# Quarters at the end of an eight-core MLP kernel: the last layers' second half split, the output product in column tiles, the last steps on VectorE

## The chip, the cores and the metric

The kernel runs on all 8 cores of one Trainium2 chip. Each core computes 512 of the 4096 rows of the batch with the same program, and nothing is exchanged between cores. The metric is the device time in microseconds of the slowest core, as the median of several runs.

## The reference

```python
oh = one_hot(z, 48).reshape(4096, 48 * 48)
x = oh @ w1.T + b1                      # 512 features
x = relu(_bn(x, g1, be1, m1, v1))
x = x @ w2.T + b2                       # 256 features
x = relu(_bn(x, g2, be2, m2, v2))
for i in range(2):
    r = x
    h = relu(_bn(x @ rw1[i].T + rb1[i], ...))
    h = _bn(h @ rw2[i].T + rb2[i], ...)
    x = relu(h + r)
return (x @ wout.T + bout).reshape(-1)  # one number for each row
```

`_bn` is a batch norm with fixed statistics: a scale and a shift for each feature. All of it is float32.

## The kernel before, in words

Features lie on partitions, the core's 512 rows of the batch on the free axis. The first layer multiplies one-hot columns, built by VectorE, with the weights split in a high and a low part: 144 matmuls of 512 columns into the four banks `fc1_ps`. ScalarE normalises them into `h1`.

From there on the batch is worked in two halves of 256 columns (`parts`, line 152): the first half sums into `even_ps` and `odd_ps` in turn, the second into `fc1_ps[:2]` and `fc1_ps[2:]`. While PE works on one half, the other half's sums are normalised. In each of the two blocks PE does the first layer of both halves (sums to `hid` by `norm_relu`, line 292, on ScalarE), then the second layer of both. VectorE scales a second layer's sums and adds the residual into `presum` (line 420), and ScalarE adds the shift and applies the relu (line 334) into `x[i + 1]`. `layer` (line 241) has the input chunk `k` outside and the output block `m` inside, and waits for each chunk by itself.

The output product (line 284) multiplies `wout`, one column of weights, with the 256 columns of a half, in two calls that sum over `m`. ScalarE adds `bout` (line 341) into `y_row`, and SP stores 256 numbers of each half (line 179), then waits for both stores (line 181). Each engine runs its program in the order in which it is written, and semaphores tie the engines together.

```python
for n, (cols, _, odd) in enumerate(parts):
    for m in range(M2):
        pe.wait_ge(x_ready[BLOCKS], M2 * n + m + 1)
        end = nc.tensor.matmul(odd[0][0:1, cols], wout[:, m:m + 1], ...)
    end.then_inc(y_summed, 1)
```

Of the kernel before, what the change touches and what calls it, by code (L numbers as in the profile page):

```python
# [53 lines left out]
half = TB // PARTS  # L54

# [13 lines left out]
def w_res(i, second):  # L69
    return M1 + (2 * i + second) * M2  # L70


def mlp_kernel(nc, z_t, w1_t, dense_t, bn_vectors, wout_t, bout, y):
    with ExitStack() as ctx:
# [6 lines left out]
        def sem(name):  # L81
# [65 lines left out]
        y_ready = sem("y_ready")  # L147
# [5 lines left out]
                 (slice(half, TB), fc1_ps[:M2], fc1_ps[M2:])]  # L153

# [6 lines left out]
        def _(sp):  # L161
# [33 lines left out]
        def _(pe):  # L195
# [57 lines left out]

            one_w = nc.const_aps.tensor(1.0, [P, P], BF16)
# [18 lines left out]
            for i in range(BLOCKS):  # L273
                for n, (cols, _, odd) in enumerate(parts):
                    layer(odd, cols, w_res(i, 0), x[i], M2, x_ready[i], M2 * n, first_summed[i])
                for n, (cols, even, _) in enumerate(parts):
                    layer(even, cols, w_res(i, 1), hid[i], M2, hid_ready[i], M2 * n,
                          second_summed[i])
            pe.wait_ge(wout_in, 16)
            for n, (cols, _, odd) in enumerate(parts):  # L280
                for m in range(M2):

                    pe.wait_ge(x_ready[BLOCKS], M2 * n + m + 1)
                    end = nc.tensor.matmul(odd[0][0:1, cols], wout[:, m:m + 1],  # L284
                                           x[BLOCKS][:, m, cols], start=(m == 0),
                                           stop=(m == M2 - 1))
                end.then_inc(y_summed, 1)

        @block.scalar
        def _(act):  # L290
# [31 lines left out]
            for i in range(BLOCKS):  # L322
# [6 lines left out]
                for n, (cols, _, _) in enumerate(parts):  # L329
                    for m in range(M2):  # L330

# [4 lines left out]
                                             ).then_inc(x_ready[i + 1], 1)  # L336
            act.wait_ge(bout_in, 16)
            for n, (cols, _, odd) in enumerate(parts):

                act.wait_ge(y_summed, n + 1)  # L340
                nc.scalar.activation(y_row[:, cols], odd[0][0:1, cols], ACT.Identity,  # L341
                                     bias=bout_sb[:, 0:1]).then_inc(y_ready, 1)

        @block.vector
        def _(dve):
# [68 lines left out]
            for i in range(BLOCKS):  # L414
                for n, (cols, even, _) in enumerate(parts):
# [55 lines left out]
```

## Time and profile before

| what | value |
|---|---|
| time, median of 3 runs | 65.51 us (65.42 to 65.73) |
| the profiled execution's own time | 65.31 us |
| its span, slowest core (of 62.7 to 63.4) | 63.4 us |
| PE busy | 60.2 us, 95% of the span |
| DVE busy / ACT busy | 30.0 us (47%) / 26.3 us (41%) |
| DMA, mean over the span | 102 GB/s, nearly all in the first third |

The span reaches from the first to the last instruction of the slowest core; the time also holds what lies around the program. PE is TensorE's matmuls, PEld its weight loads, DVE is VectorE, ACT ScalarE, SPq the queue of SyncE, which issues the DMAs. A call of a float32 matmul shows as two records, each with a weight load ahead of it, so a dense layer of one half, four calls, is 8 records.

### The profile page before, as it was taken

How to read it: one execution, taken by the hardware profiler on the slowest of the kernel's cores; microseconds unless marked ns; L12 is line 12 of the kernel's file. 1: busy time of each engine (PE TensorE's matmuls, PEld its weight loads, DVE VectorE, ACT ScalarE, POOL GpSimd, SP SyncE). 2: the span in 40 equal slices, each digit the busy share in tenths (PEclk: the TensorE clock that was granted, in tenths of full speed). 3: DMA queues.
4: the chain of work that ended last, by engine and by line, in shares of the span. 5: the costliest groups of instructions: out<-in, count | busy, mean ns of one | idle time of the engine just before them, and what ended most of it. 6: DMA issues, size and time to landing. Idle time of an engine off the chain costs nothing.

```text
span 63.4 us, 724 instructions; the slowest of 8 cores (62.7 to 63.4 us)
## 1 busy us (share of the span) xinstructions
PE 60.2 (95%) x259; PEld 46.9 (74%) x259; DVE 30.0 (47%) x61; ACT 26.3 (41%) x50; POOL 1.3 (2%) x7
## 2 busy tenths in 40 slices
PE   5979999999999999999999999999999999999960
PEld 1226688888888888888888888888888888888410
DVE  3339599999999999997300000000000145005500
ACT  5312486196595500001000666050455455664570
POOL 6200000000000000000000000000000000000000
PEclk9999999999999999999999999999999999999999
DMA  0795899999999960000000000000000000000000
GB/s 0 142 147 190 294 385 364 279 345 298 329 336 354 325 269 0 0 10 0 0 0 0 0 0 0 0 0 0 0 0 10 0 0 0 0 0 0 0 0 1
DMA packets 1801, 6.47 MB, mean 102 GB/s; under 512 B 468, under 2 KB 470, under 8 KB 1670
## 3 DMA queue, kind: packets, MB, share of 16 engines
q1 hardware_dynamic: 1798, 6.43, 33.0%
q8 instruction: 2, 0.03, 0.2%
q14 instruction: 1, 0.01, 0.0%
HBM read 6.43 MB, written 0.00 MB: 101 GB/s over the span
## 4 chain that ended last, share of the span: by engine, by line
PE 91%; DMA 4%; ACT 1%; DVE 1%; issue 0%
PE fc_ps L198 52%; PE fc_ps L246 16%; PE even_ps L246 11%; PE odd_ps L246 5%; DMA z_rows<-z_t 4%; PE even_ps L261 2%; PE odd_ps L284 2%; PE fc_ps L284 1%; ACT y_row L341 1%; DVE z_exact L404 1%; PE odd_ps L261 1%; PE odd_ps L203 1%
## 5 line engine op out<-in xcount | busy, mean ns | idle before, releaser
L198 PE MATMUL fc_ps<-onehot,w_hi 128*128 128x512 f32 x72 | 21.5, 394 | 0.0
L198 PE MATMUL fc_ps<-onehot,w_lo 128*128 128x512 f32 x72 | 21.4, 392 | 0.0
L198 PEld LDWEIGHTS fc_ps<-onehot,w_hi 128*128 128x128 f32 x72 | 13.4, 188 | 3.3 <-issue 0.3
L198 PEld LDWEIGHTS fc_ps<-onehot,w_lo 128*128 128x128 f32 x72 | 13.4, 188 | 3.1 <-DVE w_lo L361 0.2
L420 DVE SCALAR_TENSOR_TENSOR presum<-even_ps,bn_scale,x 128x256 f32<-128x256 f32 x4 | 1.8, 484 | 24.1 <-PE even_ps L246 24.1
L361 DVE TENSOR_TENSOR w_lo<-w_raw,w_hi 128x512 fp32r<-128x512 f32 (+1 forms) x21 | 12.4, 603 | 0.7 <-ACT w_hi L302 0.7
L306 ACT ACTIVATE w_hi<-w_raw 128x512 fp32r<-128x512 f32 x15 | 8.5, 623 | 4.3 <-DMA w_raw<-w_t 4.2
L353 DVE TENSOR_SCALAR onehot<-even_ps,cats 128x512 fp32r<-128x512 f32 x12 | 8.9, 743 | 0.8 <-PE even_ps L261 0.8
L292 ACT ACTIVATE h<-fc_ps,bn_shift,bn_scale 128x512 f32<-128x512 f32 x4 | 3.1, 778 | 7.8 <-PE fc_ps L198 7.8
L334 ACT ACTIVATE x<-presum,bn_shift 128x256 f32<-128x256 f32 x8 | 3.8, 508 | 4.0 <-DVE presum L420 4.0
L353 DVE TENSOR_SCALAR onehot<-odd_ps,cats 128x512 fp32r<-128x512 f32 x6 | 4.4, 738 | 0.0
L302 ACT ACTIVATE w_hi<-w_raw 128x256 fp32r<-128x256 f32 x6 | 2.2, 409 | 4.3 <-DMA w_raw<-w_t 4.3
L246 PE MATMUL odd_ps<-x,dense_w 128*128 128x256 f32 x16 | 3.8, 379 | 0.0
L246 PE MATMUL fc_ps<-hid,dense_w 128*128 128x256 f32 x16 | 3.8, 379 | 0.0
L246 PE MATMUL fc_ps<-x,dense_w 128*128 128x256 f32 x16 | 3.8, 379 | 0.0
L246 PE MATMUL even_ps<-hid,dense_w 128*128 128x256 f32 x16 | 3.8, 379 | 0.0
L246 PE MATMUL fc_ps<-h,dense_w 128*128 128x256 f32 x16 | 3.6, 379 | 0.0
L246 PE MATMUL even_ps<-h,dense_w 128*128 128x256 f32 x16 | 3.6, 379 | 0.0
L257 PE MATMUL odd_ps<-const-bfloat16-1.0 128*128 128x512 bf16 x6 | 2.7, 623 | 0.8 <-PEq L464 0.8
L246 PEld LDWEIGHTS even_ps<-h,dense_w 128*128 128x128 f32 x16 | 3.0, 190 | 0.4
L246 PEld LDWEIGHTS odd_ps<-x,dense_w 128*128 128x128 f32 x16 | 3.0, 190 | 0.4
L246 PEld LDWEIGHTS fc_ps<-hid,dense_w 128*128 128x128 f32 x16 | 3.0, 190 | 0.4
(45 smaller groups left out, 31.1 us busy)
## 6 DMA issues: line engine op xcount, KB each, us to landing
w_raw<-w_t SPq DMA_DIRECT2D x4, 768.0 KB, 11.9
dense_w<-dense_t SPq DMA_DIRECT2D x1, 1536.0 KB, 17.0
w_raw<-w_t SPq DMA_DIRECT2D x4, 256.0 KB, 5.6
w_raw<-w_t SPq DMA_DIRECT2D x1, 512.0 KB, 7.1
z_rows<-z_t SPq DMA_DIRECT2D x1, 96.0 KB, 2.5
vectors<-bn_vectors SPq DMA_DIRECT2D x1, 35.0 KB, 14.1
y<-y_row SPq DMA_DIRECT2D x2, 1.0 KB
wout<-wout_t SPq DMA_DIRECT2D x1, 1.0 KB, 13.6
```

Source lines behind the costliest of these rows:

```text
L198: return nc.tensor.matmul(fc1_ps[m][:, :], w[:, k, cols], onehot[:, k % SLOTS, :], start=first, stop=last)
L246: last = nc.tensor.matmul(out_ps[m][:, cols], dense_w[:, w_chunk + k, m * P:(m + 1) * P], src[:, k, cols], start=(k == 0), stop=(k == k_ch ...
L257: nc.tensor.matmul(odd_ps[1][:, :], one_w, one_rows, start=True, stop=True)
L261: nc.tensor.matmul(z_ps[g][:, :], pick[:, g, :, :].rearrange("n c g -> n (c g)"), z_exact[:, :], start=True, stop=True).then_inc(z_spread, 1)
L284: end = nc.tensor.matmul(odd[0][0:1, cols], wout[:, m:m + 1], x[BLOCKS][:, m, cols], start=(m == 0), stop=(m == M2 - 1))
L292: return nc.scalar.activation(out, sums, ACT.Relu, bias=bn_shift[:, col:col + 1], scale=bn_scale[:, col:col + 1])
L302: nc.scalar.activation(w1_hi[:, k, cols], w1_raw[:, k, cols], ACT.Copy).then_inc(w1_hi_ready, 1)
L306: nc.scalar.activation(w1_hi[:, k, :], w1_raw[:, k, :], ACT.Copy).then_inc(w1_hi_ready, 1)
L334: nc.scalar.activation(x[i + 1][:, m, cols], presum[i][:, m, cols], ACT.Relu, bias=bn_shift[:, col:col + 1]).then_inc(x_ready[i + 1], 1)
L353: nc.vector.tensor_scalar(onehot[:, k % SLOTS, :], z_ps[g][:, :], cats[:, cg:cg + 1], None, ALU.is_equal).then_inc(onehot_ready, 1)
L361: nc.vector.tensor_tensor(w1_lo[:, k, cols], w1_raw[:, k, cols], w1_hi[:, k, cols].bitcast(F32), ALU.subtract).then_inc(w1_lo_ready, 1)
L420: nc.vector.scalar_tensor_tensor(presum[i][:, m, cols], even[m][:, cols], bn_scale[:, col:col + 1], x[i][:, m, cols], ALU.mult, ALU.add).t ...
```

## The change

The last block's second layer takes its second half as two quarters of 128 columns (`tail_parts`): the third quarter sums into `fc1_ps[:2]`, the fourth into `odd_ps`. A new `layer_by_block` has the output block `m` outside, so that one block's sum is done after two of the four calls; it waits for all input chunks at its start. The output product is made by quarters of 128 columns, 8 calls instead of 4: the first quarter's sum goes to partition 0 and the second's to partition 32 of the same bank, the third's to partition 0 of `fc1_ps[3]`, the fourth's to partition 32 of `even_ps[0]`. The calls of the first two quarters alternate. VectorE makes the relu of the fourth quarter's second block (before, ScalarE made all of them) and the evictions of the first and fourth quarter; ScalarE those of the second and third. SP stores three quarters in one DMA when their evictions are done; ScalarE waits for the fourth quarter's eviction and issues its store from its own queue.

```diff
+quarter = half // 2
+Y_ROW = 32
...
+        tail_parts = [(slice(0, half), even_ps), (slice(half, half + quarter), fc1_ps[:M2]),
+                      (slice(half + quarter, TB), odd_ps)]
+        quarters = [slice(i * quarter, (i + 1) * quarter) for i in range(4)]
+        y_out = [fc1_ps[2][0:1, quarters[0]], fc1_ps[2][Y_ROW:Y_ROW + 1, quarters[1]],
+                 fc1_ps[3][0:1, quarters[2]],
+                 even_ps[0][Y_ROW:Y_ROW + 1, quarters[3]]]
...
-            for n, (cols, _, _) in enumerate(parts):
-                sp.wait_ge(y_ready, n + 1)
-                sp.dma_start(y[:, cols], y_row[:, cols]).then_inc(y_stored, 16)
-            sp.wait_ge(y_stored, 16 * PARTS)
+            sp.wait_ge(y_early_ready, 3)
+            early = slice(0, half + quarter)
+            sp.dma_start(y[:, early], y_row[:, early]).then_inc(y_stored, 16)
+            sp.wait_ge(y_stored, 16 * 2)
...
+            def layer_by_block(out_ps, cols, w_chunk, src, k_chunks, src_ready, before, summed):
+                pe.wait_ge(src_ready, before + k_chunks)
+                for m in range(M2):
+                    for k in range(k_chunks):
+                        last = nc.tensor.matmul(out_ps[m][:, cols],
+                                                dense_w[:, w_chunk + k, m * P:(m + 1) * P],
+                                                src[:, k, cols], start=(k == 0),
+                                                stop=(k == k_chunks - 1))
+                    last.then_inc(summed, 1)
+            def y_product(q, m):
+                return nc.tensor.matmul(y_out[q], wout[:, m:m + 1], x[BLOCKS][:, m, quarters[q]],
+                                        start=(m == 0), stop=(m == M2 - 1))
...
+            end = BLOCKS - 1
+            cols, sums = tail_parts[0]
+            layer(sums, cols, w_res(end, 1), hid[end], M2, hid_ready[end], 0, second_summed[end])
+            for cols, sums in tail_parts[1:]:
+                layer_by_block(sums, cols, w_res(end, 1), hid[end], M2, hid_ready[end], M2,
+                               second_summed[end])
...
+            for m in range(M2):
+                pe.wait_ge(x_ready[BLOCKS], m + 1)
+                for q in (0, 1):
+                    last = y_product(q, m)
+            last.then_inc(y_summed, 1)
+            for m in range(M2):
+                pe.wait_ge(x_ready[BLOCKS], M2 + m + 1)
+                last = y_product(2, m)
+            last.then_inc(y_summed, 1)
+            pe.wait_ge(x_ready[BLOCKS], 2 * M2 + 1)
+            y_product(3, 0)
+            pe.wait_ge(x_end_ready, 1)
+            y_product(3, 1).then_inc(y_summed, 1)
...
+                        if i == BLOCKS - 1 and n == len(tail_parts) - 1 and m == M2 - 1:
+                            continue
...
+            for q in (1, 2):
+                act.wait_ge(y_summed, q)
+                nc.scalar.activation(y_row[:, quarters[q]], y_out[q], ACT.Identity,
+                                     bias=bout_sb[:, 0:1]).then_inc(y_early_ready, 1)
+            act.wait_ge(y_late_ready, 1)
+            act.dma_start(y[:, quarters[3]], y_row[:, quarters[3]]).then_inc(y_stored, 16)
...
+            dve.wait_ge(presum_ready[BLOCKS - 1], len(tail_parts) * M2)
+            nc.vector.tensor_scalar(x[BLOCKS][:, M2 - 1, cols], presum[BLOCKS - 1][:, M2 - 1, cols],
+                                    bn_shift[:, col:col + 1], 0.0, ALU.add, ALU.max
+                                    ).then_inc(x_end_ready, 1)
+            dve.wait_ge(bout_in, 16)
+            dve.wait_ge(y_summed, 1)
+            nc.vector.tensor_scalar(y_row[:, quarters[0]], y_out[0], bout_sb[:, 0:1], None,
+                                    ALU.add).then_inc(y_early_ready, 1)
+            dve.wait_ge(y_summed, 3)
+            nc.vector.tensor_scalar(y_row[:, quarters[3]], y_out[3], bout_sb[:, 0:1], None,
+                                    ALU.add).then_inc(y_late_ready, 1)
```

PE's program from the last block's second layer to its end, before (tiles are named without their numbers: `fc_ps` is any of `fc1_ps`):

```order
L246 MATMUL fc_ps<-hid,dense_w 128x256 [waits hid1_ready]
L246 MATMUL fc_ps<-hid,dense_w 128x256
L246 MATMUL fc_ps<-hid,dense_w 128x256 [waits hid1_ready]
L246 MATMUL fc_ps<-hid,dense_w 128x256
L284 MATMUL odd_ps<-x,wout 1x256 [waits x2_ready,wout_in]
L284 MATMUL odd_ps<-x,wout 1x256 [waits x2_ready]
L284 MATMUL fc_ps<-x,wout 1x256 [waits x2_ready] x2
L74 UNCONDITIONAL_BRANCH
```

And the same stretch now:

```order
L273 MATMUL fc_ps<-hid,dense_w 128x128 [waits hid1_ready]
L273 MATMUL fc_ps<-hid,dense_w 128x128 x3
L273 MATMUL odd_ps<-hid,dense_w 128x128 [waits hid1_ready]
L273 MATMUL odd_ps<-hid,dense_w 128x128 x3
L280 MATMUL fc_ps<-x,wout 1x128 [waits x2_ready,wout_in]
L280 MATMUL fc_ps<-x,wout 1x128
L280 MATMUL fc_ps<-x,wout 1x128 [waits x2_ready]
L280 MATMUL fc_ps<-x,wout 1x128
L280 MATMUL fc_ps<-x,wout 1x128 [waits x2_ready] x2
L280 MATMUL even_ps<-x,wout 1x128 [waits x2_ready]
L280 MATMUL even_ps<-x,wout 1x128 [waits x_end_ready]
L78 UNCONDITIONAL_BRANCH
```

The four calls of 256 columns on `hid` (L246) became two groups of four of 128 (L273) into different banks, each group with one wait at its start, and the four product calls (L284) became eight (L280), the last with a wait of its own for VectorE's relu.

The end of VectorE's program in the last block, now (before, it ended with the four `presum` operations of 128x256):

```order
L474 SCALAR_TENSOR_TENSOR presum<-even_ps,bn_scale,x 128x256 [waits second_summed1] x2
L474 SCALAR_TENSOR_TENSOR presum<-fc_ps,bn_scale,x 128x128 [waits second_summed1] x2
L474 SCALAR_TENSOR_TENSOR presum<-odd_ps,bn_scale,x 128x128 [waits second_summed1] x2
L480 TENSOR_SCALAR x<-presum,bn_shift 128x128 [waits presum1_ready]
L485 TENSOR_SCALAR y_row<-fc_ps,bout_sb 1x128 [waits y_summed,bout_in]
L488 TENSOR_SCALAR y_row<-even_ps,bout_sb 1x128 [waits y_summed]
```

Behind the four additions of 128 columns stand three operations that were on ScalarE: one relu, and the evictions of the first and the fourth quarter.

The end of ScalarE's program, now:

```order
L383 ACTIVATE x<-presum,bn_shift 128x256 [waits presum1_ready] x2
L383 ACTIVATE x<-presum,bn_shift 128x128 [waits presum1_ready] x3
L391 ACTIVATE y_row<-fc_ps,bout_sb 1x128 [waits y_summed,bout_in]
L391 ACTIVATE y_row<-fc_ps,bout_sb 1x128 [waits y_summed]
L395 DMA y<-y_row 1x128 [waits y_late_ready]
```

Before, four relus of 128x256 and two evictions of 1x256 stood here; the store is new on this engine's queue and stood as the second of two on SP's.

## Rows read from the trace of the kernel before

**Rows 1.** The page: head, PE's busy time, the chain that ended last.
```profile
span 63.4 us, 724 instructions; the slowest of 8 cores (62.7 to 63.4 us)
...
PE 60.2 (95%) x259; PEld 46.9 (74%) x259; DVE 30.0 (47%) x61; ACT 26.3 (41%) x50; POOL 1.3 (2%) x7
...
PE 91%; DMA 4%; ACT 1%; DVE 1%; issue 0%
```
**Rows 2.** The chain in order of time: start us, length us, what.
```profile
0.74 2.55 DMA z_rows<-z_t
...
56.09 1.73 PE even_ps L246 x8
57.81 1.73 PE fc_ps L246 x8
59.54 0.95 PE odd_ps L284 x4
60.49 0.88 PE fc_ps L284 x4
61.37 0.02 issue
61.40 0.47 ACT y_row L341
```
**Rows 3.** Busy time by stretch; behind POOL the granted clock (PEclk).
```profile
54.00:57.00 3.00, 3.00 (x15) 2.64 (x14) 0.00 (x0) 2.01 (x4) 0.00 (x0) 1.00 0.00 0
57.00:60.00 3.00, 3.00 (x15) 2.15 (x14) 1.77 (x4) 1.27 (x3) 0.00 (x0) 1.00 0.00 0
60.00:61.00 1.00, 1.00 (x7) 0.33 (x4) 0.06 (x1) 1.00 (x3) 0.00 (x0) 1.00 0.00 0
```
**Rows 4.** Timeline from 57 us: start, length, engine, line, operation, records, [idle before].
```profile
57.65 1.89 PE L246 MATMUL fc_ps<-hid,dense_w 128*128 128x256 f32 x8
...
59.47 0.52 PEld L284 LDWEIGHTS odd_ps<-x,wout 128*1 128x1 f32 x4 [0.33 <-issue]
59.47 1.02 PE L284 MATMUL odd_ps<-x,wout 128*1 128x256 f32 x4
...
60.33 1.03 PE L284 MATMUL fc_ps<-x,wout 128*1 128x256 f32 x4
...
61.08 1.06 SPq L179 DMA_DIRECT2D y<-y_row  x2
61.40 0.47 ACT L341 ACTIVATE y_row<-fc_ps,bout_sb 1x256 f32<-1x256 f32 x1 [0.34 <-PE fc_ps L284]
```
**Rows 5.** Records by tile: ns min/median/max, first and last start us.
```profile
L246 PEld LDWEIGHTS fc_ps<-x,dense_w x16: 190/190/190, 47.1 to 55.5; 128*128 128x128 f32 x16
L246 PE MATMUL fc_ps<-x,dense_w x16: 379/379/379, 47.3 to 55.7; 128*128 128x256 f32 x16
...
L284 PEld LDWEIGHTS fc_ps<-x,wout x4: 79/82/84, 60.2 to 60.8; 128*1 128x1 f32 x4
L284 PE MATMUL fc_ps<-x,wout x4: 379/379/379, 60.3 to 61.0; 128*1 128x256 f32 x4
```
**Rows 6.** Timeline of weight loads: after a stall near 7.4 us; beside 57.65.
```profile
7.40 0.19 PEld L198 LDWEIGHTS fc_ps<-onehot,w_hi 128*128 128x128 f32 x1 [0.34 <-issue]
7.40 0.30 PEld L198 LDWEIGHTS fc_ps<-onehot,w_hi 128*128 128x128 f32 x2 [0.34 <-issue]
...
57.44 0.41 PEld L246 LDWEIGHTS fc_ps<-hid,dense_w 128*128 128x128 f32 x2
57.65 0.38 PE L246 MATMUL fc_ps<-hid,dense_w 128*128 128x256 f32 x1
```
**Rows 7.** Groups by line and shape: busy us, mean ns of one, idle before.
```profile
L353 DVE TENSOR_SCALAR onehot<-even_ps,cats 128x512 fp32r<-128x512 f32 x12 | 8.9, 743 | 0.8 <-PE even_ps L261 0.8
...
L334 ACT ACTIVATE x<-presum,bn_shift 128x256 f32<-128x256 f32 x8 | 3.8, 508 | 4.0 <-DVE presum L420 4.0
...
L420 DVE SCALAR_TENSOR_TENSOR presum<-fc_ps,bn_scale,x 128x256 f32<-128x256 f32 x4 | 1.8, 484 | 1.6 <-PE fc_ps L246 1.6
...
L341 ACT ACTIVATE y_row<-fc_ps,bout_sb 1x256 f32<-1x256 f32 x1 | 0.5, 465 | 0.3 <-PE fc_ps L284 0.3
```
**Rows 8.** The stores' issue on SP's queue, and SP's longest waits: us, times, longest.
```profile
L179 SPq DMA_DIRECT2D y<-y_row x2: 259/262/264, 61.1 to 61.9; - x2
...
SPq L74 <- DMA y<-y_row: 0.9, 1, 0.9
```
**Rows 9.** Timeline of VectorE: two steps of the small chain, each waiting for the last.
```profile
29.50 0.17 DVE L383 TENSOR_SCALAR bn_tmp<-bn_tmp 128x14 f32<-128x14 f32 x1
29.71 0.18 DVE L384 TENSOR_TENSOR bn_tmp<-bn_tmp 128x14 f32<-128x14 f32 x1
```

More of the change, by code:

```diff
@@ L146, in mlp_kernel @@
         y_summed = sem("y_summed")
-        y_ready = sem("y_ready")
+        x_end_ready = sem("x_end_ready")
+        y_early_ready = sem("y_early_ready")
+        y_late_ready = sem("y_late_ready")
         y_stored = sem("y_stored")
@@ L275, in _ @@
                     layer(odd, cols, w_res(i, 0), x[i], M2, x_ready[i], M2 * n, first_summed[i])
-                for n, (cols, even, _) in enumerate(parts):
-                    layer(even, cols, w_res(i, 1), hid[i], M2, hid_ready[i], M2 * n,
-                          second_summed[i])
-            pe.wait_ge(wout_in, 16)
[L280 to L287, printed above, removed]
+                if i < BLOCKS - 1:
+                    for n, (cols, even, _) in enumerate(parts):
+                        layer(even, cols, w_res(i, 1), hid[i], M2, hid_ready[i], M2 * n,
+                              second_summed[i])
+            end = BLOCKS - 1
[4 more added lines that the diff above has]
+                               second_summed[end])
+            pe.wait_ge(wout_in, 16)
+            for m in range(M2):
[11 more added lines that the diff above has]
+            y_product(3, 1).then_inc(y_summed, 1)
         @block.scalar
@@ L328, in _ @@
                                   bn_res(i, 0) + m).then_inc(hid_ready[i], 1)
-                for n, (cols, _, _) in enumerate(parts):
+                for n, cols in enumerate([part[0] for part in
+                                          (parts if i < BLOCKS - 1 else tail_parts)]):
                     for m in range(M2):
+                        if i == BLOCKS - 1 and n == len(tail_parts) - 1 and m == M2 - 1:
+                            continue
                         act.wait_ge(presum_ready[i], M2 * n + m + 1)
@@ L337, in _ @@
             act.wait_ge(bout_in, 16)
[L338 to L342, printed above, removed]
+            for q in (1, 2):
[4 more added lines that the diff above has]
+            act.dma_start(y[:, quarters[3]], y_row[:, quarters[3]]).then_inc(y_stored, 16)
         @block.vector
@@ L414, in _ @@
             for i in range(BLOCKS):
-                for n, (cols, even, _) in enumerate(parts):
+                for n, (cols, sums) in enumerate([part[:2] for part in
+                                                  (parts if i < BLOCKS - 1 else tail_parts)]):
                     for m in range(M2):
@@ L419, in _ @@
                         col = bn_res(i, 1) + m
-                        nc.vector.scalar_tensor_tensor(presum[i][:, m, cols], even[m][:, cols],
+                        nc.vector.scalar_tensor_tensor(presum[i][:, m, cols], sums[m][:, cols],
                                                        bn_scale[:, col:col + 1], x[i][:, m, cols],
```

## The prediction

> **What bounds the kernel now.** I read the page first, then the chain of waits, then the timeline of the last 6 us. On the page the reader is to see that TensorE is busy for 95% of the span and that the chain that ended last lies on it for 91% [rows 1]. The chain in order of time shows where it leaves TensorE: from the last hidden layer on it runs through four blocks of PE without a break, then through one ScalarE eviction of 0.47 us and out [rows 2]. So at the end nothing but PE's own stream and the way out behind it sets the time; VectorE and ScalarE are idle in places, but they are in time. The granted clock is 1.00 in every stretch of the end, the level of 2.4 GHz [rows 3], so no duration below needs scaling. The profiled execution took 65.31 us, of which 63.4 are its span; the sum is made against it. It stands 0.20 us under the median of 65.51, so I apply the difference to the median.
>
> The timeline gives the end of before [rows 4]. The second half's last dense matmuls start at 57.65 and take 1.89 us for 8 records (4 calls, two records each). A record lasts 0.379 [rows 5], so 7 steps lie in 1.51 us: one record each 0.216 us. Ninth place would be 57.65 + 8 x 0.216 = 59.38, but the first product with the one-column weights starts at 59.47: **0.09 us are lost where the shape of the weights changes** (its load waited for "issue", not for data). Eight product records follow, again 0.216 apart, the last ending 60.33 + 1.03 = 61.36. ScalarE starts at 61.40 (0.04 later), ends at 61.87, and the store is issued at about 61.89, since the two issues of 0.26 end at 62.14. From the issue to the end of the span is a fixed 1.5 us. All I need is when the last store is issued.
>
> **The quarters of the last dense layer.** 4 calls of 256 columns become 8 of 128: 16 records instead of 8, half as long, but each with its own weight load of 128 columns. Half the stream is 0.108. The load's record is 0.190 long and starts when the matmul before it starts [rows 5, 6]. If the next matmul had to wait for its end, a slot would be 0.19. Another row says it need not: after a stall a load starts at 7.40 and lasts to 7.59; the two loads there cover 0.30 in all, so the second, also 0.19 long, starts at 7.51. A load starts as the matmul ahead of it begins to stream, so that matmul streamed 0.11 after its own load began, with the load's record still open [rows 6]. A one-column load has a record of 82 ns [rows 5], and 190 - 82 = 108 is the same figure again. I take 0.11 a slot and keep 0.19 as the upper end. Sixteen slots are 1.76 against 1.73, so this part costs 0.03: the first product can start at 57.65 + 1.76 + 0.09 = 59.50 instead of 59.47.
> By the Trainium skill, "TensorE: Matmul & The Clock Gate", section "LDWEIGHTS (loading the stationary operand)", a load takes its columns divided by 1.2 per ns, an estimate of 107 ns here, whatever the rows. That speaks against ever getting less than about 0.11 for narrow matmuls, and by it the sum would be the one above; the trace agrees (190 - 82 = 108).
>
> **The output product.** 4 calls of 256 columns become 8 of 128: 16 records. One after another these are 15 slots of 0.11 to the last start, 59.50 + 1.65 = 61.15, against 60.98 before. But the calls of the first two quarters alternate between output rows 0 and 32, and the fourth quarter lies in row 32 again. These calls use one column of weights, yet a record takes exactly as long as one with 128 columns [rows 5], so the rest of the array is unused. If neighbours on different rows stream at once, the last record of one call goes beside the first of the next: in the order q0, q1, q0, q1, q2, q2, q3, q3 the row changes five times, so 5 slots are saved, and the last record starts 10 slots in: 59.50 + 1.10 = 60.60. No row shows two matmuls at once; bounds for a pair are 0.00 and 0.11 between their starts, or 0.11 + 0.09 if each change of row costs what the change of shape costs. I take the lower end, since the row nearest in kind, a weight load beside a running matmul, starts with it and lies beside it for 0.19 of 0.216 [rows 5, 6], and since a one-column load holds up nothing: the first product's load and matmul both start at 59.47 [rows 4].
> By the Trainium skill, "TensorE: Matmul & The Clock Gate", section "The mechanism", matmuls on different column tiles start about 4 ns apart; by that the pairs cost 5 x 0.004 = 0.02 us more, an estimate. No run here shows it yet.
>
> **The way out.** A record shrinks by its 0.108 of stream to 0.27, so the last ends at 60.87. The last eviction moves from ScalarE with 256 elements (0.465) to VectorE with 128. VectorE reading PSUM takes 484 ns for 256 columns and 742 for 512 [rows 7], about 1.0 ns a column, so 0.355 for 128; I take 0.35. 60.87 + 0.04 + 0.35 + 0.02 = 61.28 for the issue, against 61.89: **0.61 us less**. The store is now issued by ScalarE's queue. No row has a store from there; the nearest is SP's, 0.26 for the issue and 0.9 of waiting after it [rows 8], which I take. The upper end is the first transfer on a queue in this trace, z_rows: 2.55 from issue to landing [rows 2] against about 1.2, but with 96 KB, so up to 1.4 worse; the lower end is 0.1 better.
>
> **What lies beside it.** Last dense record: starts 57.65 + 15 x 0.11 = 59.30, ends 59.57; VectorE adds until 59.96; its relu starts 0.04 later (a wait on itself costs the 0.21 to 0.17 gap of the small chain [rows 9]) and takes 0.17 (14 columns) to 0.29 (128 at 1.0 ns), so 60.29, and PE has it at 60.34. PE comes to it in slot 9, 60.49: hidden, by 0.15. ScalarE's three relus of 128 take about 0.40 each (508 for 256, less 0.11); the last ends near 59.96 and PE wants it in slot 7, 60.27. The first-quarter eviction on VectorE waits for PE until 60.21 and ends at 60.6, before the last one is due at 60.91; behind that wait only the last eviction is queued. ScalarE evicts the second and third quarter by 60.94; SP's store of three quarters, which waits for that, is issued at 60.96 and lands before the other. Behind ScalarE's wait for the last eviction stands only its store. If PE went faster than I say, VectorE's relu would be next: 0.15 more and the rest is gone.
>
> Forecast: 65.51 - 0.61 = **64.90 us**, own range 64.75 to 65.15 (slot 0.11 to 0.12, issue 0.1 better to 0.2 worse).
>
> **Rivals.**
> *The products run one after another.* For it: no row shows two at once, and records of one tile are never closer than 0.216. Last start 61.15, end 61.42, issue 61.83: 0.06 less, 65.45. Chance 0.28.
> *Each change of output row costs the 0.09 of a change of shape.* Five changes, 0.45, on top of the serial order: 65.51 - 0.06 + 0.45 = 65.90, slower. For it: that gap of 0.09 exists [rows 4]; against it: the shape is the same here, only the row differs. The Trainium skill, "TensorEngine Tiling (Array Packing)", section "Key Properties", says a change of tiling mode drains TensorE, but not a mere change of tile; by it the switch of 0.09 is paid once, and the trace shows that one. Chance 0.09.
> *The weight load becomes the bound.* Slots of 0.19 in the quarters: 16 x 0.08 = 1.28 more, 65.51 - 0.61 + 1.28 = 66.18, slower. It wins back the whole gain from a slot of 0.148. For it: the load's record is longer than the new stream; against it: rows 6. Chance 0.07.
> *ScalarE's store is slow*, by 0.4 or more: about 65.35. Chance 0.06.
>
> **How the numbers follow.** Forecast 0.50. A measurement here can tell about 0.5%, 0.33 us: faster means below 65.18, slower above 65.84. Faster: the forecast with all but 0.02 of its own spread, 0.48. Slower: the second and the third rival, 0.16. Between: serial, the slow store and that 0.02, together 0.36. The range runs from 64.75 to 65.75: it holds the forecast, the serial case with its slot up to 0.12, and the slow store, and leaves out 0.16 to 0.2.
>
> **What would show it.** Right: the quarters' matmul records 0.11 apart; product records of neighbouring calls starting within a few ns of each other where the output row changes, and a product stage of about 1.1 us; last record about 0.27; VectorE's last eviction near 0.35; span near 62.8. Wrong: quarter records 0.19 apart; product records all 0.11 apart (serial) or 0.2 at each change of row; PE waiting for VectorE's relu; more than 1.6 us from ScalarE's issue to the end.

## The result and the profile after

The changed kernel takes **65.01 us** (median of 6 runs) against 65.59 of the kernel before in the same comparison: ratio 0.9874, 95% [0.9825, 0.9923]. A second comparison gave 64.89 against 66.04, ratio 0.9835 [0.9789, 0.988], just under the 0.985 to 0.992 that was expected of it. The forecast was 64.90. The medians are of all runs, while the ratios, and the mean spans below, leave out the few that fell in a slower state, such as one of the six (66.71), so a ratio is not quite the quotient of the two medians.

The profiled execution took 65.28 us and its slowest core's span is 63.5, where before had 65.31 and 63.4 [rows 1]. So these two executions alone would show no gain. The heads of the page and the chain tell why:

```profile
span 63.5 us, 763 instructions; the slowest of 8 cores (61.9 to 63.5 us)
...
PE 60.7 (96%) x275; PEld 48.5 (76%) x275; DVE 31.4 (49%) x66; ACT 26.2 (41%) x51; POOL 1.3 (2%) x7
...
PE 96%; DVE 1%; issue 0%
```

The chain in order of time, after, its slowest core (3):

```profile
5.21 34.36 PE fc_ps L213 x144
...
58.57 0.89 PE fc_ps L273 x8
59.46 0.89 PE odd_ps L273 x8
...
61.54 0.34 DVE y_row L488
```

The same view of core 0 of that execution, then of the slowest core before:

```profile
4.72 33.25 PE fc_ps L213 x144
```
```profile
5.65 33.17 PE fc_ps L198 x144
```

The first layer's 144 matmuls, which the change doesn't touch, took 34.36 us on core 3 and 33.25 on core 0 of one execution. That scatter of 1.1 us is larger than the change, and it lies some 19 us ahead of the lines that changed; what causes it stays open. So the change is read from the **end stage**, worked out for every core from its own records: from the first record of the second half's last dense matmuls to the end of the core's span. Before it is 5.73 to 5.79 us (median 5.76) on the eight cores, after 5.07 to 5.11 (5.08): **0.68 less by the medians, 0.66 to 0.69 on each core**, and in the second comparison the changed kernel has 5.06 to 5.11 again. 0.68 is 1.0% of the time. That lies inside the first interval (0.8 to 1.8%) and under the second (1.2 to 2.1%). In that comparison the spans of all cores are 0.73 shorter on average (63.30 to 62.57), near the 0.68, but the slowest core's is 0.87 shorter, and the time outside the span fell by another 0.17. Why that part fell is not shown.

The timeline of the end, after, core 3 (the rows of before are [rows 4]):

```profile
58.41 1.05 PE L273 MATMUL fc_ps<-hid,dense_w 128*128 128x128 f32 x8
...
59.30 1.06 PE L273 MATMUL odd_ps<-hid,dense_w 128*128 128x128 f32 x8
...
60.28 0.71 PE L280 MATMUL fc_ps<-x,wout 128*1 128x128 f32 x9
60.78 0.29 DVE L480 TENSOR_SCALAR x<-presum,bn_shift 128x128 f32<-128x128 f32 x1
...
60.78 0.27 PE L280 MATMUL even_ps<-x,wout 128*1 128x128 f32 x1
60.83 0.27 PE L280 MATMUL fc_ps<-x,wout 128*1 128x128 f32 x1
...
60.89 0.27 PE L280 MATMUL even_ps<-x,wout 128*1 128x128 f32 x1
60.94 0.38 PE L280 MATMUL fc_ps<-x,wout 128*1 128x128 f32 x2
...
61.12 0.38 PE L280 MATMUL even_ps<-x,wout 128*1 128x128 f32 x2
61.54 0.34 DVE L488 TENSOR_SCALAR y_row<-even_ps,bout_sb 1x128 f32<-1x128 f32 x1 [0.19 <-PE even_ps L280]
61.76 0.26 SPq L194 DMA_DIRECT2D y<-y_row  x1
61.91 0.46 ACTq L395 DMA_DIRECT2D y<-y_row  x1
```

Records by tile, after, core 3 (ns min/median/max, first and last start), which answer to [rows 5]:

```profile
L273 PEld LDWEIGHTS odd_ps<-hid,dense_w x8: 192/192/192, 59.2 to 60.0; 128*128 128x128 f32 x8
L273 PE MATMUL odd_ps<-hid,dense_w x8: 275/275/275, 59.3 to 60.1; 128*128 128x128 f32 x8
...
L280 PE MATMUL fc_ps<-x,wout x12: 270/272/273, 60.3 to 61.0; 128*1 128x128 f32 x12
```

The granted clock is 1.00 here as it was in [rows 3], the level of 2.4 GHz (60 to 61 us, behind POOL):

```profile
60.00:61.00 1.00, 1.00 (x17) 0.77 (x16) 0.87 (x3) 0.69 (x3) 0.00 (x0) 1.00 0.00 0
```

What to see. The 16 dense records come in two groups of eight that start 0.89 us apart, a slot of 0.11 for each, although a weight load's record is 0.19. The product rows say more. Nine records of `fc_ps` lie in 0.71 us; one lasts 0.27, so their eight steps take 0.44, where one after another at 0.11 they would take 0.88. Two narrower windows of that view, core 3, cut the row so that the pairs are seen:

```profile
60.28 0.28 PE L280 MATMUL fc_ps<-x,wout 128*1 128x128 f32 x2
...
60.28 0.39 PE L280 MATMUL fc_ps<-x,wout 128*1 128x128 f32 x4
```

Two records start within 0.01 us of each other (0.006), the next two 0.11 later. And the `even_ps` records, the fourth quarter's in row 32, start at 60.78 and 60.89, *between* `fc_ps` records of the third quarter in row 0 (60.83, 60.94), though every call of the third quarter stands ahead of them in PE's program. That is not the pairing of neighbours that the prediction assumed.

From the start of the end stage, core 1 before against core 3 after, the 0.68 splits so (us; the parts add to 0.69 by rounding):

| part | before | after | difference | predicted |
|---|---|---|---|---|
| to the first product record | 1.82 | 1.88 | +0.06 | +0.03 |
| first to last product record | 1.51 | 0.94 | -0.56 | -0.41 |
| the last record | 0.38 | 0.27 | -0.11 | -0.11 |
| its end to the store's issue | 0.53 | 0.41 | -0.12 | -0.12 |
| issue to the end | 1.55 | 1.59 | +0.04 | 0 |

### The profile page after: what moved, and what is told of

It reads as the page before. It is cut to its first block, busy times and chain, and to the rows that moved or that the text cites. A ratio compares the mean times of both kernels' runs of the same rounds, so it can differ in the third digit from the quotient of the medians.

```text
span 63.5 us, 763 instructions; the slowest of 8 cores (61.9 to 63.5 us)
## 1 busy us (share of the span) xinstructions
PE 60.7 (96%) x275; PEld 48.5 (76%) x275; DVE 31.4 (49%) x66; ACT 26.2 (41%) x51; POOL 1.3 (2%) x7
## 4 chain that ended last, share of the span: by engine, by line
PE 96%; DVE 1%; issue 0%
PE fc_ps L213 54%; PE fc_ps L261 14%; PE even_ps L261 11%; PE odd_ps L261 5%; PE odd_ps L286 4%; PE odd_ps L273 1%; PE fc_ps L273 1%; PE even_ps L290 1%; PE fc_ps L280 1%; PE odd_ps L218 1%; PE odd_ps L290 1%; DVE y_row L488 1%; PE even_ps L280 1%
## 5 line engine op out<-in xcount | busy, mean ns | idle before, releaser
L213 PE MATMUL fc_ps<-onehot,w_hi 128*128 128x512 f32 x72 | 22.3, 406 | 0.0
L213 PE MATMUL fc_ps<-onehot,w_lo 128*128 128x512 f32 x72 | 22.1, 404 | 0.0
L213 PEld LDWEIGHTS fc_ps<-onehot,w_hi 128*128 128x128 f32 x72 | 13.9, 195 | 3.3
L213 PEld LDWEIGHTS fc_ps<-onehot,w_lo 128*128 128x128 f32 x72 | 13.9, 193 | 3.3
L383 ACT ACTIVATE x<-presum,bn_shift 128x256 f32<-128x256 f32 (+1 forms) x9 | 3.9, 471 | 3.3 <-DVE presum L474 3.2
L261 PEld LDWEIGHTS fc_ps<-h,dense_w 128*128 128x128 f32 x16 | 3.0, 190 | 0.4
L261 PEld LDWEIGHTS fc_ps<-x,dense_w 128*128 128x128 f32 x16 | 3.0, 190 | 0.4
```

Source lines behind the costliest of these rows:

```text
L213: return nc.tensor.matmul(fc1_ps[m][:, :], w[:, k, cols], onehot[:, k % SLOTS, :], start=first, stop=last)
L261: last = nc.tensor.matmul(out_ps[m][:, cols], dense_w[:, w_chunk + k, m * P:(m + 1) * P], src[:, k, cols], start=(k == 0), stop=(k == k_ch ...
L383: nc.scalar.activation(x[i + 1][:, m, cols], presum[i][:, m, cols], ACT.Relu, bias=bn_shift[:, col:col + 1]).then_inc(x_ready[i + 1], 1)
```

## The experiments

Two theories were on trial. **Theory A**: TensorE behaves as if it kept a queue for each output row; a call waits for the one ahead in its own row and for its data, not for calls on other rows, and what ends the product stage is the relu of the fourth quarter, from VectorE. **The rival**: PE keeps its program's order and only neighbours on different rows pair up. Beside them stand the terms of the sum: the slot of 0.11, the 0.09 at the change of shape, VectorE's part, and the store by ScalarE. All kernels are edits of the changed one and are judged by the end stage (median over the eight cores; after has 5.08, with 0.944 from the first to the last product record). "Issue to end" differs by 0.05 between even and odd cores; odd ones are compared.

### All outputs in one row

```diff
-        y_out = [fc1_ps[2][0:1, quarters[0]], fc1_ps[2][Y_ROW:Y_ROW + 1, quarters[1]],
-                 fc1_ps[3][0:1, quarters[2]],
-                 even_ps[0][Y_ROW:Y_ROW + 1, quarters[3]]]
+        y_out = [fc1_ps[2][0:1, quarters[0]], fc1_ps[3][0:1, quarters[1]],
+                 even_ps[1][0:1, quarters[2]], even_ps[0][0:1, quarters[3]]]
```

> All four quarters' products go to output row 0, each in its own bank; nothing else differs from the changed kernel. Measured by two lengths of its trace: the product stage (start of the first product record to start of the last, 0.94 us in the changed kernel: 60.28 to 61.23) and the end stage (first record of the third quarter's dense matmuls to the end of the span, 5.07 to 5.11 on the eight cores of the changed kernel). Theory: products run side by side because their output rows lie in different groups of the array; with one row all 16 follow each other 0.109 apart, so the product stage is 15 x 0.109 = 1.64 and the end stage 5.09 + 0.69 = 5.78. Rival: one-column weights are enough for products to run side by side, or the saving came from the shorter records; then the product stage stays near 0.94 and the end stage near 5.09.

Measured: 5.70, products 1.635. Its timeline (core 5):

```profile
59.67 1.03 PE L280 MATMUL fc_ps<-x,wout 128*1 128x128 f32 x8
...
60.54 1.04 PE L280 MATMUL even_ps<-x,wout 128*1 128x128 f32 x8
```

Sixteen records now lie end to end, 0.109 apart: 0.69 more in the products, of which the stores, now 0.42 apart, give back 0.05 on odd cores and 0.08 on even ones (below). The row of the output alone is worth 0.62. What is left of the gain, 5.76 - 5.70 = 0.06, is what the prediction gave for its serial rival.

### The first two quarters one after the other

```diff
-            for m in range(M2):
-                pe.wait_ge(x_ready[BLOCKS], m + 1)
-                for q in (0, 1):
-                    last = y_product(q, m)
-            last.then_inc(y_summed, 1)
+            for q in (0, 1):
+                for m in range(M2):
+                    pe.wait_ge(x_ready[BLOCKS], m + 1)
+                    last = y_product(q, m)
+                last.then_inc(y_summed, 1)
```

(The later waits on `y_summed` count one more.)

> The first quarter's two product calls are written ahead of the second quarter's two, so rows 0 and 32 no longer alternate; each quarter's sum has a semaphore step of its own. Theory A, from the trace of the changed kernel, where records of row 32 start between earlier calls' records of row 0: the two rows run as queues of their own, ahead of program order, so the order does not matter and the product stage stays at 0.94 and the end stage at 5.09. Theory B, that of the prediction: matmuls start in program order and only neighbours on different rows pair up; then the last start lies 12 slots of 0.109 in, the product stage is 1.31 and the end stage 5.46.

Measured: products 0.944, end stage 5.13. Its timeline (core 3):

```profile
61.69 0.71 PE L280 MATMUL fc_ps<-x,wout 128*1 128x128 f32 x9
...
62.19 0.27 PE L280 MATMUL even_ps<-x,wout 128*1 128x128 f32 x1
...
63.22 0.26 SPq L194 DMA_DIRECT2D y<-y_row  x1
63.31 0.47 ACTq L394 DMA_DIRECT2D y<-y_row  x1
```

Nine records in 0.71 us once more, though the two rows no longer alternate in the program: the second quarter's calls run beside the first quarter's, four records further up. The rival falls, theory A stands. The alternation is worth nothing in the products. The 0.05 at the end is not PE's: ScalarE's store is issued 0.10 behind SP's here instead of 0.15, and takes 1.64 from issue to end instead of 1.59.

### The fourth quarter's dense layer in pieces of 64 columns

```diff
+            for m in range(M2):
+                for piece in range(2):
+                    cols = slice(half + quarter + piece * (quarter // 2),
+                                 half + quarter + (piece + 1) * (quarter // 2))
+                    for k in range(M2):
+                        last = nc.tensor.matmul(odd_ps[m][:, cols], ...)
+                last.then_inc(second_summed[end], 1)
```

> The fourth quarter's dense matmuls are made in pieces of 64 columns: 16 records instead of 8, with half the columns each and a weight load of 128 columns for each. Theory: a record's slot cannot go under the 0.11 that its weight load takes to stream in, so the 16 records take 16 x 0.11 = 1.76 instead of 0.89 and the end stage becomes 5.09 + 0.88 = 5.97. Rival: the slot is set by the columns that stream (0.056 each), so the 16 records take 0.9 and the end stage stays near 5.09. A third, that the load's whole record of 0.19 bounds a slot once the stream is short: 3.0 and an end stage of 7.2.

Measured: 5.92. Its timeline (core 7):

```profile
59.37 1.87 PEld L321 LDWEIGHTS odd_ps<-hid,dense_w 128*128 128x128 f32 x16
59.48 1.90 PE L321 MATMUL odd_ps<-hid,dense_w 128*128 128x64 f32 x16
```

two narrower windows of it, which hold the first record and the first two:

```profile
59.48 0.22 PE L321 MATMUL odd_ps<-hid,dense_w 128*128 128x64 f32 x1
...
59.48 0.33 PE L321 MATMUL odd_ps<-hid,dense_w 128*128 128x64 f32 x2
```

and its records by tile:

```profile
L321 PE MATMUL odd_ps<-hid,dense_w x16: 222/275/275, 59.5 to 61.1; 128*128 128x64 f32 x16
```

Half the columns, the same slot: 16 records in 1.90 us, less one record of 0.28, is 15 steps of 0.11. The first record, whose load ran beside a matmul of 128 columns, lasts 0.22, and the second starts 0.058 after it (0.33 less 0.275), so 64 columns by themselves take about 0.06, and matmuls can start that close. The other 15 records last 0.275 and start 0.11 apart, as do the weight loads (16 in 1.87 us, each 0.19 long, so 0.112 apart); the longer record reads as one that holds a wait for its load. So it is the weight load that costs 0.11, and 128 columns, which stream in 0.109 a record in the run with one row, is the width at which load and stream are equal; narrower gives nothing back.

### The end in halves, the rest as changed

The second half's dense layer and all products are made in pieces of 256 columns again; rows 0 and 32, VectorE's relu and last eviction, and ScalarE's store stay.

```diff
-        tail_parts = [(slice(0, half), even_ps), (slice(half, half + quarter), fc1_ps[:M2]),
-                      (slice(half + quarter, TB), odd_ps)]
+        tail_parts = [(slice(0, half), even_ps), (slice(half, TB), fc1_ps[:M2])]
+        halves = [slice(0, half), slice(half, TB)]
...
+        y_out = [fc1_ps[2][0:1, halves[0]], even_ps[0][Y_ROW:Y_ROW + 1, halves[1]]]
```

> No quarters: the second half stays one part of 256 columns, but its sums are made block by block, its product goes to row 32, and VectorE makes its last relu and its eviction, ScalarE its store, as in the changed kernel. Theory: most of the gain is the shorter chain behind the last dense matmul, in which every link handles 128 columns instead of 256. With 256 the links are: dense until 1.89 after the stage's start, 0.04, addition 0.48, 0.03, relu 0.42, 0.05, two records with the last starting 0.22 later and lasting 0.38, 0.04, eviction 0.48, 0.03, then 1.59 from the store's issue: an end stage of 5.65, against 5.09 with quarters and 5.73 to 5.79 before. Rival: the column tiles and the engines bring the gain, the quarters nothing: 5.1 to 5.2.

Measured: 5.60, products 1.251. Its timeline (core 3):

```profile
61.41 0.35 DVE L467 TENSOR_SCALAR x<-presum,bn_shift 128x256 f32<-128x256 f32 x1
...
61.82 0.59 PE L277 MATMUL even_ps<-x,wout 128*1 128x256 f32 x2
```

Of the 0.68, 0.52 need the quarters; rows, VectorE and ScalarE's queue without them make 0.16. The rows say why: VectorE's relu ends at 61.76 and PE starts its last call at 61.82; the record ahead of it in row 32 had started at 61.33, where a step of 256 columns is 0.22. Rows and quarters pay together far more than apart: in one row the quarters leave 0.06, in halves the two rows wait for the relu and leave 0.16. The last eviction is short because of its 128 columns, not because of the engine: VectorE takes 0.475 for 256 here, ScalarE 0.465 in the kernel before, and for 128 the changed kernel has 0.34 on VectorE and 0.36 on ScalarE. What VectorE gives is a free engine, since ScalarE's eviction of the third quarter lasts until 61.74 in the changed kernel and the last one starts at 61.54; no run leaves the last eviction on ScalarE.

### The last relu back on ScalarE

```diff
-                        if i == BLOCKS - 1 and n == len(tail_parts) - 1 and m == M2 - 1:
-                            continue
...
-            pe.wait_ge(x_end_ready, 1)
+            pe.wait_ge(x_ready[BLOCKS], 2 * M2 + 2)
```

(VectorE's relu is taken out.)

> The relu of the fourth quarter's second block goes back to ScalarE; nothing else differs from the changed kernel. Theory: VectorE's addition and relu, not TensorE's stream, set when the last product starts (in the changed kernel its load begins 0.05 after the relu's end). ScalarE takes 0.40 for such a relu against 0.29 on VectorE and starts it as soon, so the end stage grows by 0.115 to 5.20. Rival, as the prediction had it: the relu is hidden behind TensorE's products by 0.15, so 0.115 more changes nothing: 5.09.

Measured: 5.29, products 1.056. Its timeline (core 6):

```profile
62.56 0.74 ACT L389 ACTIVATE y_row<-fc_ps,bout_sb 1x128 f32<-1x128 f32 x2
62.58 0.09 PEld L280 LDWEIGHTS even_ps<-x,wout 128*1 128x1 f32 x2 [0.21 <-ACT x L381]
...
63.33 0.26 SPq L194 DMA_DIRECT2D y<-y_row  x1
63.38 0.54 ACTq L393 DMA_DIRECT2D y<-y_row  x1
```

PE's last call waits for ScalarE's relu, 0.11 later than for VectorE's: the last relu is on the path. The other 0.10, which was not expected, is the store: ScalarE's two evictions start only when its relus are done, so SP's store comes late, ScalarE's is issued 0.05 behind it, and its issue to end grows from 1.59 to 1.69 (odd cores).

### The third and fourth quarter with the chunk outside

The quarters' dense layers are made by `layer` instead of `layer_by_block`, so both blocks of a quarter end together.

```diff
             for cols, sums in tail_parts[1:]:
-                layer_by_block(sums, cols, w_res(end, 1), hid[end], M2, hid_ready[end], M2,
+                layer(sums, cols, w_res(end, 1), hid[end], M2, hid_ready[end], M2,
```

> The quarters' dense matmuls go back to the order with the input chunk outside, so that both blocks' sums are done at the end of their eight records instead of one after four. Theory: VectorE's addition for the first block then starts 0.22 later and is still running when the second block's sum is done; the second addition starts about 0.08 later, and since VectorE's chain sets the end, the end stage becomes 5.17. Rival: the order of the blocks is hidden behind the products: 5.09.

Measured: 5.13, products 1.050. Its timeline (core 4):

```profile
60.27 0.40 ACT L383 ACTIVATE x<-presum,bn_shift 128x128 f32<-128x128 f32 x1 [0.20 <-DVE presum L474]
...
60.73 0.27 PE L280 MATMUL even_ps<-x,wout 128*1 128x128 f32 x1
...
61.48 0.26 SPq L194 DMA_DIRECT2D y<-y_row  x1
61.73 0.50 ACTq L395 DMA_DIRECT2D y<-y_row  x1
```

Now the fourth quarter's first block is late: ScalarE's relu ends at 60.67, and PE's first call of that quarter starts at 60.73. Its four records then follow each other in row 32, and the last call starts when the row is free, at 60.94, behind VectorE's relu, which ended at 60.82. So what comes late is the first block's relu, on ScalarE, and not VectorE's second addition, as was expected. The products take 0.105 more. Half of it comes back at the end, where the stores are 0.25 apart and issue to end is 1.54 (odd cores).

### The product with 128 weight columns

PE multiplies with 128 columns of `dense_w` in place of the single column of `wout`, into whole banks, one for each quarter: the same calls, but not the output product of the reference.

```diff
-                return nc.tensor.matmul(y_out[q], wout[:, m:m + 1], x[BLOCKS][:, m, quarters[q]],
+                return nc.tensor.matmul(y_wide[q], dense_w[:, m, 0:P], x[BLOCKS][:, m, quarters[q]],
```

> The product's one column of weights is replaced by 128 columns of the dense weights (the output product is thus another one, and 128 output rows are written of which row 0 is used), one bank for each quarter. Theory: the 0.09 ahead of the first product is the change of the weights' shape, so it goes away: first product 0.11 after the last dense record's start instead of 0.20; and wide products cannot run side by side, so the product stage is 15 x 0.112 = 1.68 and the end stage 5.09 - 0.09 + 0.74 = 5.74. Rival: the gap belongs to the waits at that place (for the relu's result and the loaded weights) and stays at 0.20: 5.83.

Measured: 5.66, products 1.675. Its timeline (core 5):

```profile
59.30 1.06 PE L273 MATMUL odd_ps<-hid,dense_w 128*128 128x128 f32 x8
60.19 1.06 PE L280 MATMUL fc_ps<-x,dense_w 128*128 128x128 f32 x8
```

With the shape unchanged the first product starts 0.89 after the dense records' first, exactly eight slots: the gap from the last dense start to it is 0.111, where it is 0.205 with one-column weights. So the 0.09 belongs to the change of the weights' shape, and is paid once. With all 128 columns in use no two records start together: they are serial, 0.112 apart. The end stage is 0.08 under the expected one, since the stores, 0.43 apart, give back what they do with one row.

### One store of all 512 numbers, by SP

```diff
             sp.wait_ge(y_early_ready, 3)
-            early = slice(0, half + quarter)
-            sp.dma_start(y[:, early], y_row[:, early]).then_inc(y_stored, 16)
+            sp.wait_ge(y_late_ready, 1)
+            sp.dma_start(y[:, :], y_row[:, :]).then_inc(y_stored, 16)
...
-            act.wait_ge(y_late_ready, 1)
-            act.dma_start(y[:, quarters[3]], y_row[:, quarters[3]]).then_inc(y_stored, 16)
```

> One store of all 512 numbers by SyncE when all four evictions are done, instead of three quarters by SyncE and the last by ScalarE. Theory: ScalarE's issue of a store takes 0.46 to 0.50 against SyncE's 0.26, and only a part of that shows at the end; from issue to the end of the span it is 1.59 with ScalarE on the slowest core against 1.55 with SyncE before, so the end stage falls by 0.04 to 5.05, and the time stays the same as the changed kernel's within what can be measured, 0.8 to 1.3% under before. Rival: a longer store, or one that waits for both, costs more than ScalarE's queue: end stage 5.15 or more.

Measured: 5.14, 65.28 us against 66.00, ratio 0.9886 [0.9847, 0.9925]. Its timeline (core 1):

```profile
61.41 0.34 DVE L485 TENSOR_SCALAR y_row<-even_ps,bout_sb 1x128 f32<-1x128 f32 x1 [0.19 <-PE even_ps L280]
61.84 0.26 SPq L194 DMA_DIRECT2D y<-y_row  x1
```

The expectation missed. SP issues 0.09 after the eviction's end (61.75), ScalarE in the changed kernel 0.03 after it (61.88 to 61.91), and SP's store of 512 numbers then takes 1.60, no less than ScalarE's 1.59, where SP's of 256 took 1.55 before (odd cores). Whether the size makes that 0.05, and why SP comes later behind these two waits, was not settled.

### Both stores by SP

```diff
             sp.dma_start(y[:, early], y_row[:, early]).then_inc(y_stored, 16)
+            sp.wait_ge(y_late_ready, 1)
+            sp.dma_start(y[:, quarters[3]], y_row[:, quarters[3]]).then_inc(y_stored, 16)
```

(ScalarE's store is taken out.)

> Both stores are issued by SyncE, three quarters and then one, as the changed kernel splits them; ScalarE issues none. Theory: SyncE is still issuing the first store (0.26 from 61.76) when the last eviction is done at 61.88, so the second issue waits until 62.03, 0.12 later than ScalarE's at 61.91, and the end stage grows from 5.08 to 5.16. Rival: ScalarE's slower issue eats the 0.12, and the end stage stays within 0.03 of 5.08.

Measured: 5.21 (5.13 to 5.28), products 0.944. Its timeline (core 1):

```profile
61.80 0.34 DVE L488 TENSOR_SCALAR y_row<-even_ps,bout_sb 1x128 f32<-1x128 f32 x1 [0.19 <-PE even_ps L283]
62.03 0.26 SPq L194 DMA_DIRECT2D y<-y_row  x1
62.34 0.34 SPq L197 DMA_DIRECT2D y<-y_row  x1
```

The eviction is done at 62.14, but SP's queue is busy with the first store until 62.29 and issues the last at 62.34, 0.20 after the eviction, where ScalarE needs 0.03. That is 0.16 to 0.17 later on every core. By the medians, issuing the last store from ScalarE is worth 0.12, where 0.08 was expected. But the two kinds of core differ: on even cores 0.06, since SP's store then takes 1.47 to the end against 1.56, and on odd cores 0.18, where SP's second issue lasts 0.34 and the store takes 1.61 against 1.59.

### Two and two quarters in a store

```diff
-            sp.wait_ge(y_early_ready, 3)
-            early = slice(0, half + quarter)
+            sp.wait_ge(y_early_ready, 2)
+            early = slice(0, half)
...
-            act.wait_ge(y_late_ready, 1)
-            act.dma_start(y[:, quarters[3]], y_row[:, quarters[3]]).then_inc(y_stored, 16)
+            act.wait_ge(y_late_ready, 2)
+            act.dma_start(y[:, half:TB], y_row[:, half:TB]).then_inc(y_stored, 16)
```

(ScalarE's eviction of the third quarter counts on `y_late_ready`.)

> SyncE stores the first two quarters as soon as their two evictions are done, ScalarE the last two; nothing else differs from the changed kernel. Theory, from the traces so far: two stores' completions come at least 0.16 apart, and SyncE's store of three quarters is issued only 0.15 ahead of ScalarE's, so ScalarE's is held up by about 0.05 (issue to end of span 1.56 to 1.59; 1.49 to 1.54 where 0.25 or more lay between the issues). With two and two, SyncE's issue lies over 0.4 ahead: issue to end 1.49 to 1.54, end stage 5.03 (5.01 to 5.05 by core) against 5.08. In the time that is under 0.1%, which cannot be told from the changed kernel. Rival: the 0.05 belongs to ScalarE's queue itself, whose issue takes 0.46; then the end stage stays at 5.08.

Measured: 5.04, products 0.944, 65.27 us against 66.04, ratio 0.9864 [0.9808, 0.9919]. Its timeline (core 3):

```profile
61.05 0.26 SPq L194 DMA_DIRECT2D y<-y_row  x1
...
61.58 0.45 ACTq L395 DMA_DIRECT2D y<-y_row  x1
```

SP's store is now 0.53 ahead, and ScalarE's takes 1.56 with twice the bytes. Over the runs in which ScalarE issues the last store, odd cores:

| ScalarE's store issued behind SP's by | 0.05 | 0.10 | 0.15 (after) | 0.25 | 0.42 | 0.53 (twice the bytes) | 0.63 (twice the bytes) |
|---|---|---|---|---|---|---|---|
| its issue to the end | 1.69 | 1.64 | 1.59 | 1.54 | 1.54 | 1.56 | 1.56 |

Two stores too close hold up the later one, by 0.05 in the changed kernel.

### Four rows

As the last, and the third quarter's output goes to row 64, the fourth's to row 96.

```diff
-                 fc1_ps[3][0:1, quarters[2]],
-                 even_ps[0][Y_ROW:Y_ROW + 1, quarters[3]]]
+                 fc1_ps[3][2 * Y_ROW:2 * Y_ROW + 1, quarters[2]],
+                 even_ps[0][3 * Y_ROW:3 * Y_ROW + 1, quarters[3]]]
```

> As with two and two stores, and the four quarters' products go to rows 0, 32, 64 and 96, each row group with one quarter. Theory: the third quarter no longer waits behind the first in row 0, so its records start 0.4 earlier, but the end is set by VectorE's addition and relu of the fourth quarter, so the end stage stays at that of two and two stores, 5.03. Rival: four streams at once slow each other or TensorE takes only two at a time; then the product stage is longer than 0.94 and the end stage with it.

Measured: 5.04, products 0.943, 65.17 us against 66.04, ratio 0.9862 [0.9815, 0.991]. Its timeline (core 7):

```profile
59.71 0.62 PE L280 MATMUL fc_ps<-x,wout 128*1 128x128 f32 x12
...
60.54 0.09 PEld L280 LDWEIGHTS even_ps<-x,wout 128*1 128x1 f32 x2 [0.25 <-DVE x L480]
```

Three rows run side by side: 12 records in 0.62 us instead of 0.71 for nine. But the weight loads then pause for 0.25 until VectorE's relu is there, and the last record starts as before. PE has time to spare in the product stage, and the end of it is VectorE's. The fourth row's records start only at 60.21, behind ScalarE's relu, so four rows at once are not seen. Neither this kernel nor the last can be told from the changed one in time: in their comparison the changed kernel had 0.9835 [0.9789, 0.988].

## Why the prediction was right, and where not

Direction and time came out as forecast: 64.90 against 65.01, and a gain of 0.61 against 0.68 in the end stage. By its own steps:

- **The quarters' slot, 0.11: right**, 0.1115 measured, and the load's record of 0.19 is no bound on it. The rival with slots of 0.19 fell. The reading of [rows 6] behind it was an inference: that matmul's own record starts at 7.43, 0.03 and not 0.11 after its load, but is 0.07 longer than the next (0.47 against 0.40). That 0.11 is the load's price is shown by the pieces of 64 columns, whose loads keep 0.112 apart while a record of that width can follow another after 0.058. The first product came 0.03 later than forecast, since 16 slots are 1.784 and not 1.76.
- **0.09 at the change of shape, paid once: right**; it went away with weights of 128 columns. The rival in which each change of row costs it fell too: rows overlap, and the four rows cost nothing more.
- **The output product: right that rows stream side by side, wrong in how.** The step that failed is "in the order q0, q1, q0, q1, q2, q2, q3, q3 the row changes five times, so 5 slots are saved". PE does not keep that order across rows. Two rows with eight records each need 7 steps of 0.109, 0.76, not 10 of 0.11. The stage took 0.94, the other 0.18 being two waits in row 32: its fourth record started at 60.61, so the row was free at 60.72, and the fourth quarter's first call started at 60.78, behind ScalarE's relu; it was free again at 61.00, and the last call started at 61.12, behind VectorE's. The term was 1.10 and should have been 0.94. By the Trainium skill, "TensorE: Matmul & The Clock Gate", section "Step-by-step: what each phase is for", weight loads are pulled ahead but matmuls stay in program order. Between two rows the trace disagrees, and the trace decides here: 60.78 starts ahead of 60.83, and the run without alternation pairs up all the same. Within a pair of the changed kernel the second record starts 0.006 to 0.007 after the first, so the estimate of 0.004 for that in the prediction was near. By the Trainium skill, "TensorEngine Tiling (Array Packing)", section "Key Properties", tiles work independently of each other. The trace agrees: records of three rows start within 0.03 of each other in the run with four rows and keep the step of 0.11.
- **VectorE's relu "hidden, by 0.15": wrong.** Its time was right: it was to be with PE 60.34 - 57.65 = 2.69 into the stage, and was there at 61.12 - 58.41 = 2.71. PE was earlier than predicted and so waited for it. The prediction's sentence that with a faster PE "VectorE's relu would be next" is what happened; the runs with the relu on ScalarE (0.11 later) and with four rows (no gain) show it. That wait is why the missed 3 slots (0.33) gave 0.16 and not more.
- **Last record 0.27, last eviction 0.35: right**, 0.27 and 0.343, and the way to the issue 0.41 as predicted (0.04 + 0.35 + 0.02).
- **The store priced like SP's: off by 0.04.** ScalarE's issue lasts 0.46 against 0.26 [rows 8], and the end comes 1.59 after its start instead of 1.55, because SP's store is only 0.15 ahead; with 0.25 or more between them it takes 1.54 to 1.56. The rival of a slow store, 0.4 or more, fell.
- **The serial rival** was priced right, 0.06, and it is what one output row gives; it fell because there are two.

How close the size came is in part luck. One term gave 0.16 more than forecast, and two others took back 0.03 and 0.04, so the end stage gained 0.68 where 0.61 was forecast. And the time of single runs scatters by more than that (five of the six lie between 64.53 and 65.28 us), so 65.01 against 64.90 tests the sum far less than the end stage does.

## What to carry to other kernels

At the end of a kernel, cut float32 matmuls down to the width at which the weight load equals the stream (128 columns here) and no further, and put products with one output row each on rows 32 apart: they then run side by side, in both orders that were tried, and it is the row, not the order, that has to be arranged. Once PE is that fast, look for the next late thing behind it, relu by relu, since further rows only make PE wait. Let the last two stores be issued from two queues, the earlier one 0.25 us or more ahead.

One caution follows from the trace, though no run tested it: where rows overtake one another, a semaphore that counts finished sums says how many are done, not which. In the changed kernel `y_summed` counts all quarters. Its first step is taken by the second quarter's last call, whose last record starts only 0.006 us behind the first quarter's, and the fourth quarter's last record starts 0.18 behind the third's. The outputs were right in every run that makes the reference's product, but a semaphore for each quarter's sum would not depend on such distances.

## What the runs showed of the hardware that was not expected

- Matmuls on different output rows overtake one another: the fourth quarter's record at 60.78 belongs to a call that stands behind the third quarter's of 60.83 in the program. Two and three rows run side by side without slowing.
- Behind weight loads of 128 columns, float32 records of 64 columns keep the slot of 128, 0.11, and the record of 275 ns; only the first, whose load ran beside a wider matmul, lasts 222 ns.
- VectorE's relu took 287 ns for 128 columns and 0.35 us for 256 (in the run in halves), and [rows 9] have 0.17 for 14 columns: 1.0 ns a column at first, half of that after.
- Of two small stores issued 0.05 to 0.15 us apart on two queues, the later takes 0.05 to 0.15 longer than one issued 0.25 behind (odd cores).
